# Four score blocks moved to the end of the loop before, in a two-layer gated cross-attention kernel

## The chip, the cores and the metric

The kernel runs on one core of one Trainium2 chip. The metric is the device time of one execution, in microseconds (us). Engines are named as in the profile: PE (matrix products), DVE (vectors), ACT (functions by table), POOL (general, also issues scattered transfers), SP (issues transfers). They run their own instruction streams and wait for one another by semaphores.

## The reference, cut to what matters

Sixty-four batches of 128 tokens with 128 features, each with a context of 120 tokens, pass two layers. A layer is gated cross-attention (16 heads of 64) and a gated mixture of experts. Cut from the reference:

```python
# layer 0, attention
f_q, f_k, f_v = project(x), project(ctx), project(ctx)    # layernorm, then @ W_in, 16 heads of 64
dots = einsum('bhnd,bhmd->bhnm', f_q, f_k)
attn = dots / (norm(f_q) * norm(f_k).T + 1e-8)            # cosine, no softmax
out = einsum('bhnm,bhmd->bhnd', attn, f_v) @ W_out + b_out
# layer 0, experts: sigmoid router, the best 2 of 8, and a shared one
probs = sigmoid(x @ Wr.T + rb);  scores, idx = top_k(probs, 2)
out = expert_shared(x) + sum over e of cw[..., e] * expert_e(x)     # silu(x Wg) * (x Wu), then Wd
# layer 1, attention: causal softmax of q k / 8 over the context, with padding mask
# layer 1, experts: 8 routed in 4 groups, 4 chosen, and a shared one
```

Each part is added to its input with a gate (tanh of a scalar for the attention and for the experts).

## The kernel before

Batches go in 16 groups of NB = 4. A table `SECTIONS` lists the program's sections and the stages in each; a stage has one function per engine (`t_...` on PE, `a_...` on ACT, `v_...` on DVE, `p_...` on POOL, `s_...` on SP), and `run_stages` writes the stages of a section on each engine in the table's order. So the order on an engine is written out by hand, and the engines are tied by counts of semaphores, which `At` works out from the table `RAISED`. A section with more than one trip is a loop.

The sections are: OPEN (weights, first group's projections), ATTN0 (a loop of 15: attention of group g, projections of group g+1, router and shared expert of group g, routed rows scattered to memory by expert), ROUTED (the last group, a table of expert blocks, pads of zeros), EXPERTS (72 blocks of 256 routed rows, loop), TURN (gather for group 0, projections of layer 1), and FIRST1, ATTN1, CLOSE for layer 1.

In ATTN0 the stages are N, L0B, L0A, F0K, Q, F0Y, W. What the steps of this text need:

- *L0B* is the attention of a group, in BLK = 16 score blocks s (a pair of heads for a batch half; 120 x 512 scores). PE makes the scores (`key_scores`, lines 1795 and 1796). The cosine's two lengths enter by logarithms: SP loads rows of them from memory (`load_logs`, line 547, `er<-scratch`, ring of RING = 8 buffers), ACT makes one function of them (line 1011), and DVE multiplies it with the scores (line 1272, a *weighted block*). Every second step PE forms an attention output (line 1776), DVE scales it by rows `ab` (line 1281, `oT`), and PE projects it (line 1785). At steps 5, 7, 11 and 13 DVE also normalises the next group's input: statistics of `x_in` and `c_in` (line 1158), later `xn_L0A` (line 1167), for which POOL supplies the reciprocal roots (lines 759 to 778).
- *F0K* turns keys (`turn_keys`, line 1739), ranks the router's eight probabilities on DVE (`router0`: lines 1487 to 1497, then `sel`, line 1512), and forms the hidden units of the shared expert (line 1566, `pT_hid`). `sel` also lets POOL scale the values (line 797) and add the bias to the input (line 809).
- *F0Y*: PE's down projection (line 2032) and its counts of rows per expert (lines 2039 to 2044), then on DVE `x2` (line 1570), the rows' places (`spot`, line 1573), the picks of the two best (lines 1578 and 1580), and `pos` (line 1586).
- *W*: SP stores `x2` and the positions (lines 614 to 617), POOL issues eight scatters (line 822), waits for them to land (line 825) and goes on to the next loop's norms.

In TURN, H loads a group's positions back (lines 665 to 667), DVE works out where its rows lie (line 1458 and after), POOL gathers (line 855); G adds up and norms; QA and QB turn the tiles and make, for each of eight tiles, a query, a key and a value product (lines 1700 to 1704), with the first four score blocks of layer 1.

## Time and profile before

| | |
|---|---|
| time, median of 3 runs | 2617.71 us (2615.17 to 2622.23) |
| the profiled execution's own time | 2615.97 us |
| its span, first to last instruction | 2614.4 us |
| PE busy | 2236.5 us (86%) |
| DVE busy | 1737.4 us (66%) |
| ACT busy | 1539.8 us (59%) |
| POOL busy | 1172.3 us (45%) |
| mean granted clock of PE | 0.927 |
| chain that ended last | PE 35%, issue 30%, POOL 18%, DVE 9%, DMA 4% |

The busy time of an engine is an average over sections with different limits; the chain follows back from the last instruction to what released each step, and "issue" in it is time in which an engine waited for nothing that the profile shows. The first section lasts until about 62 us, the loop ATTN0 to about 1109 us, ROUTED to 1176, EXPERTS to 1386, TURN to 1436, and layer 1 fills the rest.

### The profile page before, as it was taken

How to read it: one execution, taken by the hardware profiler on the slowest of the kernel's cores; microseconds unless marked ns; L12 is line 12 of the kernel's file. 1: busy time of each engine (PE TensorE's matmuls, PEld its weight loads, DVE VectorE, ACT ScalarE, POOL GpSimd, SP SyncE). 2: the span in 40 equal slices, each digit the busy share in tenths (PEclk: the TensorE clock that was granted, in tenths of full speed). 3: DMA queues.
4: the chain of work that ended last, by engine and by line, in shares of the span. 5: the costliest groups of instructions: out<-in, count | busy, mean ns of one | idle time of the engine just before them, and what ended most of it. 6: DMA issues, size and time to landing. Idle time of an engine off the chain costs nothing.

```text
span 2614.4 us, 59113 instructions
## 1 busy us (share of the span) xinstructions
PE 2236.5 (86%) x17770; PEld 1837.9 (70%) x17770; DVE 1737.4 (66%) x4077; ACT 1539.8 (59%) x4488; POOL 1172.3 (45%) x1375
## 2 busy tenths in 40 slices
PE   4688888888888888859995899999999999999996
PEld 2576676766677666738994777777777777777774
DVE  4567766677666777643333677787777777777873
ACT  4466666656666666613332767777666666677760
POOL 3244444444444444422223555555555555555541
PEclk9789989999988999979997999999999999999996
DMA  2643434443334433327873011111111111111121
GB/s 81 180 113 113 113 113 113 113 113 110 112 110 113 108 102 103 110 82 211 230 230 91 22 30 40 28 30 38 40 40 40 36 40 30 39 40 30 29 26 41
DMA packets 326350, 221.13 MB, mean 85 GB/s; under 512 B 31328, under 2 KB 303776, under 8 KB 326304
## 3 DMA queue, kind: packets, MB, share of 16 engines
q1 hardware_dynamic: 311936, 174.14, 24.3%
q0 software_dynamic: 14368, 46.42, 6.6%
q8 instruction: 23, 0.38, 0.1%
q14 instruction: 23, 0.19, 0.0%
HBM read 189.80 MB, written 34.22 MB: 86 GB/s over the span
## 4 chain that ended last, share of the span: by engine, by line
PE 35%; issue 30%; POOL 18%; DVE 9%; DMA 4%; ACT 1%; SPq 1%; POOLq 1%; DVEq 0%; ACTq 0%
POOL xs L822 5%; PE PD L1776 4%; PE PM L1785 4%; PE PA L1933 3%; POOL v_sb L797 3%; DMA ws<-cw_rows 3%; PE PD L2060 3%; POOL rst L761 2%; PE PA L2074 2%; PE PD L2074 2%; PE PD L1806 2%; DVE v_sb L1209 2%; POOL er L910 2%; PE PD L1700 2%; DVE xn_F L1167 1%
## 5 line engine op out<-in xcount | busy, mean ns | idle before, releaser
L910 POOL TENSOR_TENSOR er<-er,rrc 128x480 f32<-128x480 f32 x256 | 259.2, 1018 | 411.0 <-DVE rrc L1368 411.0
L1059 ACT ACTIVATE er<-er,nmx 128x120 f32<-128x120 f32 x1024 | 389.0, 384 | 58.0 <-DVE nmx L1325 57.3
L1011 ACT ACTIVATE er<-er,zk 120x128 f32<-120x128 f32 x1024 | 307.0, 387 | 145.9 <-DMA er<-scratch 145.5
L1776 PE MATMUL PD<-pT_hid,v_sb 120*64 120x128 f32 x3840 | 275.2, 290 | 58.6 <-DVE pT_hid L1272 42.5
L1776 PEld LDWEIGHTS PD<-pT_hid,v_sb 120*64 120x64 f32 x3840 | 218.8, 143 | 90.1 <-DVE pT_hid L1272 45.8
L797 POOL TENSOR_TENSOR v_sb<-v_sb,rkh 120x1024 f32<-120x1024 f32 x64 | 119.7, 1901 | 208.5 <-DVE sel L1512 199.1
L1059 ACT ACTIVATION_READ_ACCUMULATOR er<-er,nmx 128x1 f32 x1024 | 195.1, 191 | 0.0
L1272 DVE SCALAR_TENSOR_TENSOR pT_hid<-er,PD 120x512 f32<-120x512 f32 x256 | 163.3, 683 | 43.5 <-PE PD L1796 30.5
L1785 PE MATMUL PM<-wout_sb,oT 128*128 128x128 f32 x1024 | 153.3, 299 | 41.0 <-DVE oT L1281 40.6
L1304 DVE COPY v_sb<-PD 120x512 f32<-120x512 f32 x128 | 88.3, 692 | 134.5 <-PE PD L1704 132.8
L1321 DVE TENSOR_TENSOR er<-PD,mask_sum 128x480 f32<-128x480 f32 x256 | 164.4, 642 | 18.0 <-PE PD L1807 16.1
L1325 DVE TENSOR_REDUCE nmx<-er 128x4 f32<-128x480 f32 x256 | 167.2, 653 | 8.8
L1785 PEld LDWEIGHTS PM<-wout_sb,oT 128*128 128x128 f32 x1024 | 132.5, 204 | 57.1 <-DVE oT L1281 48.5
L1064 ACT ACTIVATE pT_hid<-PA 120x512 f32<-120x512 f32 x256 | 149.7, 586 | 38.7 <-PE PA L1933 37.3
L1806 PE MATMUL PD<-kT,qT 64*128 64x120 f32 x1024 | 151.3, 293 | 20.0 <-DVE oT L1363 18.4
L1806 PEld LDWEIGHTS PD<-kT,qT 64*128 64x128 f32 x1024 | 130.0, 197 | 51.6 <-issue 24.3
L1795 PE MATMUL PD<-qT,kT 64*120 64x128 f32 x1024 | 163.5, 310 | 0.7 <-ACT kT L989 0.7
L1796 PE MATMUL PD<-qT,kT 64*120 64x128 f32 x1024 | 163.5, 310 | 0.0
L1016 ACT ACTIVATE qT<-PA,bq_sb 128x512 f32<-128x512 f32 x128 | 88.1, 689 | 119.3 <-PE PA L1704 118.6
L1933 PE MATMUL PA<-ident,er 128*120 128x128 f32 x1024 | 157.5, 280 | 0.7 <-POOL er L910 0.7
L1795 PEld LDWEIGHTS PD<-qT,kT 64*120 64x120 f32 x1024 | 139.8, 207 | 19.9 <-issue 19.4
L1807 PE MATMUL PD<-kT,qT 64*128 64x120 f32 x1024 | 151.4, 293 | 0.0
(316 smaller groups left out, 6261.2 us busy)
## 6 DMA issues: line engine op xcount, KB each, us to landing
er<-scratch SPq DMA_DIRECT2D x256, 240.0 KB, 5.3
ab<-scratch SPq DMA_DIRECT2D x256, 128.0 KB
ws<-w_all POOLq DMA_DIRECT2D x74, 384.0 KB, 3.5
ws<-cw_rows SPq DMA_DIRECT2D x64, 256.0 KB, 5.0
xs_in<-xs SPq DMA_DIRECT2D x75, 128.0 KB, 3.4
ys<-ys_sb SPq DMA_DIRECT2D x74, 128.0 KB, 2.4
x_in<-x_kept SPq DMA_DIRECT2D x17, 256.0 KB, 2.6
x_in<-x SPq DMA_DIRECT2D x16, 256.0 KB, 3.1
```

What stands on the lines that cost most here:

```text
L797: pool.tensor_tensor(val, val, rkh[:, b * H:(b + 1) * H].unsqueeze(2).broadcast_to([SC, H, DH]), ALU.mult).then_inc(vs_ready, 1)
L910: pool.tensor_tensor(blk, blk, rrc[:, n % RING, :].unsqueeze(2).broadcast_to([128, HB, SC]), ALU.mult).then_inc(pnorm, 1)
L1011: last = nc.scalar.activation(row, row, ACT.Tanh, bias=zk[:, head:head + 1])
L1059: last = nc.scalar.activation(row, row, ACT.Exp, bias=nmx[:, n % RING, i:i + 1], scale=-1.0, accum_out=rsm[:, n % RING, i:i + 1])
L1321: nc.vector.tensor_tensor(blk, bank(at, job)[:, 0:HB * SC].rearrange("p (h k) -> p h k", h=HB), maskb[:, n * HB // H, :].unsqueeze(1).broa ...
L1325: nc.vector.tensor_reduce(nmx[:, n % RING, :], blk, AX_X, ALU.min).then_inc(rmax, 1)
L1776: last = pe.matmul(dst[64 * (i % 2):64 * (i % 2) + 64, (i // 2) * S:(i // 2 + 1) * S], v_sb[:, b, h * DH:(h + 1) * DH], pT[:, (2 * k + i % ...
L1785: last = pe.matmul(PM[:, b * D:(b + 1) * D], oT[:, k % 2, i, :], weights[:, 4 * half + i, :], start=(half == 0 and i == 0), stop=(half == ...
L1795: up = pe.matmul(even[0:SC, cols], kT[0:64, b, t, :], qT[0:64, t, b * S:(b + 1) * S], start=True, stop=True)
L1796: low = pe.matmul(odd[0:SC, cols], kT[64:128, b, t, :], qT[64:128, t, b * S:(b + 1) * S], start=True, stop=True)
L1806: up = pe.matmul(even[:, cols], qT[0:64, t, b * S:(b + 1) * S], kT[0:64, b, t, :], start=True, stop=True)
L1933: last = pe.transpose(dst[0:SC, i * S:(i + 1) * S], er[:, n % RING, i * SC:(i + 1) * SC], ident[:])
```

## The change

Six edits are made together.

1. A new stage LEAD holds the first LEAD = 4 score blocks of a group: their scores on PE, the functions on ACT, the weighted blocks on DVE, and the loads of rows for blocks 8 to 11 on SP. It stands at the end of the loop before (for group g+1, behind F0Y), and L0B begins at block 4. The helper `later` takes the moved jobs off the counts.
2. F0Y on DVE is split: a new stage P with the picks and the positions stands behind LEAD. The store of `x2` waits for `x2` alone.
3. The router's counts come from two matmuls with 32 columns in place of eight, and DVE makes a running sum over the four batches (`base_row`). The hidden units' products stand between the two halves of the ranking.
4. Key turns wait for the copies of their own batch, in place of all.
5. Of the eight pads of zeros, four are issued on SP and four on ACT.
6. The positions of group 0 and the loads of its context are moved from TURN to ROUTED. QA and QB give way to KV (the context's turn, all keys and values, ahead of G) and QS (queries and the first four score blocks, behind it).

```diff
...
-QM = 5
+LEAD = 4
...
-    "L0B": LN1 | {"xn1": NB, "tanh": BLK, "zq_in": 16 * BLK // RING, "ab_in": 32 * NB},
+    "L0B": LN1 | {"xn1": NB, "tanh": BLK - LEAD, "zq_in": 16 * BLK // RING, "ab_in": 32 * NB},
+    "LEAD": {"tanh": LEAD},
...
-    (1, [("N", 0), ("L0A", 0), ("KT", 0), ("Q", 0)]),
-    (G - 1, [("N", 1), ("L0B", 0), ("L0A", 1), ("F0K", 0), ("Q", 1), ("F0Y", 0), ("W", 0)]),
-    (1, [("L0B", G - 1), ("F0", G - 1), ("F0Y", G - 1), ("W", G - 1), ("RT", 0), ("XF", 0)]),
+    (1, [("N", 0), ("L0A", 0), ("KT", 0), ("Q", 0), ("LEAD", 0)]),
+    (G - 1, [("N", 1), ("L0B", 0), ("L0A", 1), ("F0K", 0), ("Q", 1), ("F0Y", 0), ("LEAD", 1), ("P", 0), ("W", 0)]),
+    (1, [("L0B", G - 1), ("F0", G - 1), ("F0Y", G - 1), ("P", G - 1), ("W", G - 1), ("RT", 0), ("XF", 0), ("H", 0), ("L", 0)]),
...
-    (1, [("XL", 0), ("H", 0), ("G", 0), ("H", 1), ("QA", 0), ("QB", 0)]),
-    (1, [("G", 1), ("H", 2), ("CF", 0)]),
-    (G - 2, [("G", 2), ("H", 3), ("C", 1)]),
+    (1, [("XL", 0), ("KV", 0), ("G", 0), ("H", 1), ("QS", 0)]),
+    (1, [("G", 1), ("L", 1), ("H", 2), ("CF", 0)]),
...
+def later(job):
+
+    return job - LEAD
...
+            def s_lead(g, at):
+                for n in range(LEAD):
+                    sp.wait_ge(d_done, at("d_done", s_job(n) + 1))
+                    load_logs(g, n + RING)
...
-                        if n < BLK:
-                            sp.wait_ge(d_done, at("d_done", s_job(n - RING) + 1))
+                        if RING + LEAD <= n < BLK:
+                            sp.wait_ge(d_done, at("d_done", later(s_job(n - RING)) + 1))
                             load_logs(g, n)
...
             def s_w(g, at):

-                sp.wait_ge(d_done, at("d_done"))
+                sp.wait_ge(d_done, at.latest("F0Y")("d_done", 1))
                 sp.dma_start(x2_kept[g], x2[:]).then_inc(kept, 16)
...
-                for e in range(E):
+                for e in range(E // 2):
...
             def p_h(g, at):
                 if at.section == TURN:
-                    if at.so_far("comb") == 0:
-                        pool.wait_ge(ys_last, 32)
-                        for k in range(X_RING):
-                            pool.wait_ge(ys_stored[k], 16 + 16 * XN // X_RING)
                     gather(at)

             def p_g(g, at):
                 if at.section == TURN:
+                    pool.wait_ge(ys_last, 32)
+                    for k in range(X_RING):
+                        pool.wait_ge(ys_stored[k], 16 + 16 * XN // X_RING)
+                    gather(At(ROUTED, len(SECTIONS[ROUTED][1]) - 2, 0))
                     for step in range(4):
                         combine(at, step)
                     p_ln(at, 7)
...
+            def a_rt(g, at):
+
+                act.wait_ge(table_ready, at("table", 17))
+                act.wait_ge(moved, 1 + G)
+                for e in range(E // 2, E):
+                    end = act.value_load(ends[0:1, e:e + 1], min_val=0, max_val=ROWS - XB)
+                    act.dma_start(xs[bass.ds(end, XB), :].rearrange("(r p) d -> p r d", r=2),
+                                  zeros[:].unsqueeze(1).broadcast_to([128, 2, D])).then_inc(padded, 16)
...
+            def a_kv(g, at):
+                inputs(at, 1, a_job(at, "C"))
+                for m in range(MT):
+                    keys1(at, m)
+
+            def a_qs(g, at):
+                inputs(at, 0, a_job(at, "X"))
+                for m in range(MT):
+                    queries(at, m)
...
+            def weighted(at, s, job, n):
+
+                dve.wait_ge(tanh_ready, at("tanh", n + 1))
+                nc.vector.scalar_tensor_tensor(pT[:, s % P_RING, :, :].rearrange("p h q -> p (h q)"),
+                                               er[0:SC, s % RING, :], 1.0, bank(at, job)[0:SC, :],
+                                               ALU.add, ALU.mult).then_inc(d_done, 1)
+
+            def v_lead(g, at):
+                dve.wait_ge(scaled, 3)
+                for s in range(LEAD):
+                    weighted(at, s, s_job(s), s)
...
-            def v_qa(g, at):
-                lower_parts(at)
+            def v_kv(g, at):
+                lower_c(at, a_job(at, "C"))
                 masks(at)
-                for j in range(QM - 2):
-                    values1(at, j, v1_job(j))
+                for j in range(2 * NB):
+                    values1(at, j, d_job(at, "V", j))
+
+            def v_qs(g, at):
+                lower_x(at, a_job(at, "X"))
+                dve.wait_ge(mask_ready, at("mask"))
+                for n in range(EARLY):
+                    masked_scores(at, n, d_job(at, "S", n))
...
-                router0(at)
+                router0(at, 0)
                 for half in range(2):
                     dve.wait_ge(a_done, at("a_done", g0_job(at, half) + 1))
                     nc.vector.tensor_tensor(hid[:, 0, half, :], bank(at, half), sg[:, half, :], ALU.mult).then_inc(d_done, 1)
+                router0(at, 1)
...
-                counts = bank(at, 1)
-                nc.vector.tensor_tensor(spot[:], counts[:, 0:NB * E].rearrange("p (b e) -> p b e", b=NB),
-                                        start_row[:].unsqueeze(1).broadcast_to([128, NB, E]), ALU.add).then_inc(place, 1)
-                dve.wait_ge(place, at("place", 1))
-                nc.vector.tensor_tensor(start_row[:], start_row[:], counts[:, NB * E:NB * E + E], ALU.add).then_inc(d_done, 1)
+                of_batch = bank(at, 1)[:, NB * E:2 * NB * E].rearrange("p (b e) -> p b e", b=NB)
+                for b in range(1, NB):
+                    if b > 1:
+                        dve.wait_ge(place, at("place", b - 1))
+                    nc.vector.tensor_tensor(base_row[:, b, :], base_row[:, b - 1, :], of_batch[:, b - 1, :], ALU.add).then_inc(place, 1)
+                dve.wait_ge(place, at("place", NB - 1))
+                nc.vector.tensor_tensor(spot[:], bank(at, 1)[:, 0:NB * E].rearrange("p (b e) -> p b e", b=NB), base_row[:],
+                                        ALU.add).then_inc(place, 1)
+                dve.wait_ge(place, at("place", NB))
+                nc.vector.tensor_tensor(start_row, base_row[:, NB - 1, :], of_batch[:, NB - 1, :], ALU.add).then_inc(d_done, 1)
+
+            def v_p(g, at):
+                dve.wait_ge(d_done, at.latest("F0Y")("d_done", 2))
                 for k in range(2):
                     nc.vector.scalar_tensor_tensor(pick[:, k, :, :].rearrange("p b e -> p (b e)"), flat(rank), float(k), flat(spot),
                                                    ALU.is_equal, ALU.mult).then_inc(place, 1)
                     nc.vector.scalar_tensor_tensor(pick[:, 2 + k, :, :].rearrange("p b e -> p (b e)"), flat(rank), float(k), flat(prob),
                                                    ALU.is_equal, ALU.mult).then_inc(place, 1)
-                dve.wait_ge(place, at("place", 5))
+                dve.wait_ge(place, at("place", 4))
                 nc.vector.tensor_reduce(picked[:].rearrange("p k b -> p (k b)"), pick[:].rearrange("p k b e -> p (k b) e"),
                                         AX_X, ALU.add).then_inc(place, 1)
-                dve.wait_ge(place, at("place", 6))
+                dve.wait_ge(place, at("place", 5))
                 nc.vector.tensor_copy(pos[:].rearrange("p (k b) -> p k b", k=2), picked[:, 0:2, :]).then_inc(place, 1)
                 nc.vector.tensor_scalar(sc[:], picked[:, 2:4, :], gates[:, 2:3], None, ALU.mult).then_inc(place, 1)
-                dve.wait_ge(d_done, at("d_done", 2))
-                nc.vector.tensor_copy(held[:], start_row[:, 0:1]).then_inc(place, 1)
...
+                pe.wait_ge(d_done, at.latest("L0A")("d_done", 2 * b + 2))
...
+            def t_lead(g, at):
+                pe.wait_ge(scaled, 3)
+                pe.wait_ge(a_done, at("a_done"))
+                for s in range(0, LEAD, 2):
+                    key_scores(s // 2, d_bank(at, s_job(s)), d_bank(at, s_job(s + 1)))
...
+            def t_kv(g, at):
                 pe.wait_ge(craw_loaded, at("craw_in"))
+                turn_tiles(at, a_job(at, "C"), c_raw, SC, SC)
+                for m in range(MT):
+                    project_keys(at, m, at("hi", 1) if m == 0 else None, at("lo", 1))
+                    values(at, d_job(at, "V", m), (wv_hi, wv_lo), m)
+
+            def t_qs(g, at):
                 pe.wait_ge(xn2_ready, at("xn2"))
-                turn_tiles(at, 0, xn["L1"], 128, S)
-                turn_tiles(at, 1, c_raw, SC, SC)
-                project_in(at, range(QM))
-
-            def t_qb(g, at):
-                project_in(at, range(QM, MT))
-                for j in (2 * NB - 2, 2 * NB - 1):
-                    values(at, v1_job(j), (wv_hi, wv_lo), j)
-                even, odd = d_bank(at, s1_job(2)), d_bank(at, s1_job(3))
-                pe.wait_ge(a_done, at("a_done", A_JOBS["QB"]))
-                query_scores(1, even, odd)
-
-            def project_pair(at, m, job, lo):
+                turn_tiles(at, a_job(at, "X"), xn["L1"], 128, S)
+                for m in range(MT):
+                    project_queries(at, m, at("hi", 1) if m == 0 else None, at("lo", 1))
+                for k in range(EARLY // 2):
+                    even, odd = d_bank(at, d_job(at, "S", 2 * k)), d_bank(at, d_job(at, "S", 2 * k + 1))
+                    pe.wait_ge(a_done, at("a_done", a_job(at, "Q", 4 * k + 3) + 1))
+                    query_scores(k, even, odd)
...
-                pe.matmul(dst[:, 0:NB * E], earlier[:], flat_sel, start=True, stop=False, skip_group_check=True)
-                for d in range(1, NB):
-                    pe.matmul(dst[:, d * E:NB * E], ones[:], flat_sel[:, 0:(NB - d) * E], start=False, stop=(d == NB - 1),
-                              skip_group_check=True)
-                for b in range(NB):
-                    last = pe.matmul(dst[:, NB * E:NB * E + E], ones[:], flat_sel[:, b * E:(b + 1) * E], start=(b == 0),
-                                     stop=(b == NB - 1), skip_group_check=True)
-                last.then_inc(d_full, 1)
+                pe.matmul(dst[:, 0:NB * E], earlier[:], flat_sel, start=True, stop=True)
+                pe.matmul(dst[:, NB * E:2 * NB * E], ones[:], flat_sel, start=True, stop=True).then_inc(d_full, 1)
...
```

On SP, at the end of the loop ATTN0, before: the stores of `x2`, scores and positions, then the branch to the loop's top.

```order
L614 DMA x_kept<-x 128x512
L615 ISA
L616 ISA
L616 DMA sc_kept<-sc 128x8
L617 DMA pos_kept<-picked 128x8
L210 REGISTER_ALU
L210 COMPARE_AND_BRANCH
```

On SP, at the top of that loop, before (`er<-scratch` loads a block's rows of logarithms; four such loads stand there):

```order
L542 DMA x_in<-x 128x4x128
L543 ISA
L543 DMA c_in<-ctx_in 120x4x128
L608 ISA
L547 ISA
L547 DMA er<-scratch 120x4x128
```

On SP, at the end of the loop, after the change (the last two of the four loads, then the stores):

```order
L604 REGISTER_ALU
L548 ISA
L548 DMA er<-scratch 120x4x128
L619 REGISTER_ALU
L620 ISA
L620 DMA x_kept<-x 128x512
L621 ISA
L622 ISA
L622 DMA sc_kept<-sc 128x8
L623 DMA pos_kept<-picked 128x8
L220 REGISTER_ALU
L220 COMPARE_AND_BRANCH
```

The four loads moved from behind the next inputs to a place ahead of the stores, and by that ahead of the inputs at the loop's top.

On DVE, at the end of the loop, before (`pick` the two best rows, `pos` their places; L1272, a weighted block, begins the next trip):

```order
L1580 SCALAR_TENSOR_TENSOR pick<-rank,prob 128x32
L1578 SCALAR_TENSOR_TENSOR pick<-rank,spot 128x32
L1580 SCALAR_TENSOR_TENSOR pick<-rank,prob 128x32
L1582 REGISTER_ALU
L1583 TENSOR_REDUCE picked<-pick 128x16
L1585 REGISTER_ALU
L1586 CAST pos<-picked 128x8
L1587 TENSOR_SCALAR sc<-picked,gates 128x8
L1589 COPY held<-start_row 128x1
L210 REGISTER_ALU
L210 COMPARE_AND_BRANCH
L1272 SCALAR_TENSOR_TENSOR pT_hid<-er,PD 120x512 x4
```

On DVE, at the end of the loop, after the change (L1304 is a weighted block, the last two of four; L1628 and L1630 are the picks):

```order
L1304 SCALAR_TENSOR_TENSOR pT_hid<-er,PD 120x512
L1303 REGISTER_ALU
L1179 REGISTER_ALU
L1304 SCALAR_TENSOR_TENSOR pT_hid<-er,PD 120x512
L1628 SCALAR_TENSOR_TENSOR pick<-rank,spot 128x32
L1630 SCALAR_TENSOR_TENSOR pick<-rank,prob 128x32
L1628 SCALAR_TENSOR_TENSOR pick<-rank,spot 128x32
L1630 SCALAR_TENSOR_TENSOR pick<-rank,prob 128x32
L1632 REGISTER_ALU
L1633 TENSOR_REDUCE picked<-pick 128x16
L1635 REGISTER_ALU
L1636 CAST pos<-picked 128x8
```

The weighted blocks moved from behind the branch to a place ahead of the picks.

On DVE, around the ranking, before (`pT_hid<-PD,oT` are the hidden units of the shared expert):

```order
L1512 TENSOR_SCALAR sel<-rank 128x32
L1565 REGISTER_ALU
L1152 REGISTER_ALU
L1566 TENSOR_TENSOR pT_hid<-PD,oT 128x512
L1565 REGISTER_ALU
L1152 REGISTER_ALU
L1566 TENSOR_TENSOR pT_hid<-PD,oT 128x512
```

On DVE, around the ranking, after the change (`cmp_a` and `cmp_b` are its comparisons, L1607 the hidden units):

```order
L1607 TENSOR_TENSOR pT_hid<-PD,oT 128x512
L1606 REGISTER_ALU
L1179 REGISTER_ALU
L1607 TENSOR_TENSOR pT_hid<-PD,oT 128x512
L1529 REGISTER_ALU
L1530 TENSOR_TENSOR cmp_b<-cmp_b,before 128x256
L1531 REGISTER_ALU
L1532 TENSOR_TENSOR cmp_a<-cmp_a,cmp_b 128x256
L1534 REGISTER_ALU
L1535 TENSOR_REDUCE rank<-cmp_a 128x32
L1536 REGISTER_ALU
L1547 TENSOR_SCALAR sel<-rank 128x32
```

The two products of hidden units moved ahead of the second half of the ranking and of `sel`, on which POOL waits.

## Rows read from the trace of the kernel before

**Rows 1.** the page: lines of the chain that ended last; the masked score blocks' group

```profile
POOL xs L822 5%; PE PD L1776 4%; PE PM L1785 4%; PE PA L1933 3%; POOL v_sb L797 3%; DMA ws<-cw_rows 3%; PE PD L2060 3%; POOL rst L761 2%; PE PA L2074 2%; PE PD L2074 2%; PE PD L1806 2%; DVE v_sb L1209 2%; POOL er L910 2%; PE PD L1700 2%; DVE xn_F L1167 1%
...
L1321 DVE TENSOR_TENSOR er<-PD,mask_sum 128x480 f32<-128x480 f32 x256 | 164.4, 642 | 18.0 <-PE PD L1807 16.1
```

**Rows 2.** waits, 150 to 1090 us: engine, line, releaser; total us, times, longest

```profile
POOL passed L825 <- DMA xs<-xn_F,pos: 59.8, 14, 5.0
...
PE PA L1739 <- DVE v_sb L1209: 30.7, 14, 2.2
...
DVE xn_L0A L1167 <- POOL rst L778: 11.8, 12, 1.6
```

**Rows 3.** timeline, POOL, 413 to 446 us: start, duration, engine, line, operation

```profile
416.58 7.48 POOL L797 TENSOR_TENSOR v_sb<-v_sb,rkh 120x1024 f32<-120x1024 f32 x4 [13.40 <-DVE sel L1512]
424.01 1.26 POOL L809 TENSOR_TENSOR x<-x_in,bias_sb 128x512 f32<-128x512 f32 x1
426.32 0.19 POOL L819 TENSOR_TENSOR passed<-zeros 128x1 f32<-128x1 f32 x1 [1.05 <-DVE held L1589]
...
441.07 0.19 POOL L825 TENSOR_TENSOR passed<-zeros 128x1 f32<-128x1 f32 x1 [4.49 <-DMA xs<-xn_F,pos]
```

**Rows 4.** timeline, DVE, 413 to 455 us

```profile
416.34 1.29 DVE L1566 TENSOR_TENSOR pT_hid<-PD,oT 128x512 f32<-128x512 f32 x2
...
423.41 0.69 DVE L1578 SCALAR_TENSOR_TENSOR pick<-rank,spot 128x32 f32<-128x32 f32 x1
424.03 1.30 DVE L1580 SCALAR_TENSOR_TENSOR pick<-rank,prob 128x32 f32<-128x32 f32 x1
425.25 0.18 DVE L1578 SCALAR_TENSOR_TENSOR pick<-rank,spot 128x32 f32<-128x32 f32 x1
...
426.55 2.48 DVE L1272 SCALAR_TENSOR_TENSOR pT_hid<-er,PD 120x512 f32<-120x512 f32 x4 [0.30 <-issue]
429.91 0.69 DVE L1281 TENSOR_TENSOR oT<-PD,ab 128x512 f32<-128x512 f32 x1 [0.88 <-PE PD L1776]
...
444.95 1.12 DVE L1167 TENSOR_SCALAR xn_L0A<-x_in,mv,rst 128x128 f32<-128x128 f32 x4 [1.06 <-POOL rst L778]
```

**Rows 5.** timeline, SP's issues and ACT, 413 to 455 us

```profile
429.24 2.17 SPq L547 DMA_DIRECT2D er<-scratch  x4
...
434.38 7.34 ACT L1011 ACTIVATE er<-er,zk 120x128 f32<-120x128 f32 x24 [6.12 <-DMA er<-scratch]
```

**Rows 6.** windows: busy us of each engine, granted clock, DMA share, GB/s

```profile
426.00:430.00 4.00, 2.12 (x18) 1.79 (x20) 2.82 (x8) 2.26 (x8) 2.90 (x4) 0.74 0.44 133
1414.00:1422.00 8.00, 7.53 (x23) 5.78 (x24) 3.47 (x10) 4.36 (x8) 4.93 (x6) 0.55 0.12 34
```

**Rows 7.** timeline, last group and padding: POOL, SP, PE, 1140 to 1180 us

```profile
1161.39 0.19 POOL L825 TENSOR_TENSOR passed<-zeros 128x1 f32<-128x1 f32 x1 [1.33 <-DMA xs<-xn_F,pos]
...
1162.66 8.44 SPq L625 DMA_DIRECT2D xs<-zeros  x8
...
1175.73 0.66 PE L2052 MATMUL PA<-ident,xs_in 128*128 128x128 f32 x2 [15.17 <-DMA xs_in<-xs]
```

**Rows 8.** timeline, turn between the layers, 1380 to 1443 us, five engines

```profile
1388.78 0.36 SPq L665 DMA_DIRECT2D posg<-pos_kept  x1
...
1393.76 0.18 POOL L852 TENSOR_TENSOR passed<-zeros 128x1 f32<-128x1 f32 x1 [9.69 <-DVE pos_y L1466]
...
1413.25 1.11 DVE L1167 TENSOR_SCALAR xn_L<-x,mv,rst 128x128 f32<-128x128 f32 x4 [1.44 <-POOL rst L761]
...
1414.47 1.09 PE L1677 MATMUL PA<-ident,xn_L 128*128 128x128 f32 x4 [28.63 <-issue]
...
1423.52 0.39 PE L1700 MATMUL PA<-xT,wq_hi 128*128 128x512 f32 x1
...
1425.55 0.39 PE L1700 MATMUL PA<-xT,wq_hi 128*128 128x512 f32 x1
...
1436.44 0.40 ACT L1059 ACTIVATE er<-er,nmx 128x120 f32<-128x120 f32 x1
```

185 lines of the change are left out of this document (86 added, 99 removed).

## The prediction

> **What bounds the kernel now.** I read the page first. In its chain of waits the line with the largest share is no matmul but POOL's scatter of routed rows, `xs L822`, and POOL's `v_sb L797` and `rst L761` stand beside it [rows 1]. So PE is busy for most of the span, yet in the loop over the first layer (15 iterations; the one from 414 us is read here as the pattern) something else ends first. The waits of that loop say what [rows 2]: VectorE (DVE) waits for POOL's `rst L778` 12 times, nearly once an iteration, and POOL before that waits 59.8 / 14 = 4.3 us an iteration for its own scatters to land.
>
> The timeline shows the chain [rows 3, 4]. DVE's `sel` frees POOL at 416.58: 7.48 us on the values, then 1.26 us on `x`, ending at 425.27. The positions are done only then: the pick of 424.03 takes 1.30 us, the one at 425.25 takes 0.18. They release POOL at 426.32, 1.05 us behind its last multiply. Eight scatters follow until 436.58 (441.07 less its wait), then 4.49 us until they have landed, then the small operations of the norm, and at 444.95 DVE normalises the next group's input `xn_L0A`, 1.06 us late. From the positions to there it is 18.6 us of POOL and DMA in series, and the next group's projections hang on it. I take this as the bound of the loop: an edit counts where it moves this chain.
>
> **The change, part by part.**
>
> *The router's order.* The two products of hidden units (1.29 us) now stand ahead of the second half of the ranking, so `sel` comes 1.29 us later, 0.07 more for the seam: POOL's last multiply ends 1.36 us later, at 426.63. In exchange the products start about as much sooner (I take 1.6), and with them PE's down projection, `x`, the counts and the score blocks.
>
> *The rotation.* The first four weighted blocks (2.48 us from 426.55) stand ahead of the position picks, which held 423.41 to 426.5, instead of behind them: 1.6 + 3.1 = 4.7 us sooner, at 421.8. The picks follow at 424.3, while POOL still multiplies. A pick that meets POOL takes 1.30 us, one that does not 0.18; the weighted blocks, with one operand in PSUM, take 0.62 each [rows 4]. So the picks end about 1.0 us behind POOL's last multiply again, and the positions at 427.7, **+1.36**. The Trainium skill ("SBUF — State Buffer", section "Who interferes with whom") says that a DVE instruction with two SBUF inputs contends with a GpSimd instruction that reads SBUF, and one with a single SBUF input does not. By that rule the rotation buys the positions nothing; the trace agrees with 1.30 against 0.18 us.
>
> *The four loads.* The logarithms' rows of blocks 8 to 11 are issued at 429.24 before, behind the stores and the next inputs, so that they move among the scatters, and ACT idles 6.12 us for them [rows 5]. Now they go out as each block frees its buffer, from about 422.4. From 426 to 430 the DMA engines are under half busy [rows 6]: there is room ahead of the scatters. The scatters' wait has these bounds: 1.33 us for the last group's, which nothing disturbs, and 5.0 for the loop's longest [rows 2, 7]. I take 2.5, a little nearer to the quiet row than to the mean of 4.3, since the loads are what goes: −1.8. With +1.36 the chain keeps −0.45, **say −0.5 us an iteration**. On SP, the store of `x` and the two input loads wait behind these four issues of 0.54 us. The inputs then land 1 to 3 us after DVE first wants their statistics; that is covered, because POOL takes up the norm only when the scatters have landed, some ten microseconds on. Without that cover it would be those 1 to 3 us an iteration.
>
> *What is late next.* If the chain got free, DVE's own string would end the iteration. It starts at `oT` of 429.91, which needs POOL's scaled values of the first batch (1.36 later) and the weighted blocks (4.7 sooner); I work it out as 2.0 us sooner. So **−2.0** is the best an iteration can give, and **+1.36** the worst without a new collision. There are 14 full transitions: −28, −7, +19.
>
> *Seams.* The key turns wait for their batch's copies only. PE's wait is 30.7 / 14 = 2.2 us each [rows 2], but DVE and ACT pass squared norms to and fro behind it and end later: 0, at best −0.3 each (−4). *Opening:* the four issues of 0.54 us now stand ahead of the first loop's inputs, +2.2 if that binds; the earlier weighted blocks give up to −2.0 there as above; I take −0.5.
>
> *Last group and padding.* The last group's attention has no next input and no norm chain, so DVE's own −2.0 nearly holds there: −1.7 (0 to −2). SP issues the eight pads of zeros in 8.44 us, then the rows' loads, and PE waits 15.17 us for these [rows 7]. Four pads on ACT's queue, which is idle there, take 4.2 us off. The Trainium skill ("DMA: Bandwidth & Descriptors", section "Issuing engines are not separate DMA queues") says that transfers started by any engine run on the same 16 DMA engines, and a second issuer saves only the time of issue. By that rule the whole gain is issue time, at most 4.2. I take −3.5 (0 to −4.2), because the pads' landing shows too.
>
> *The turn between the layers* is the largest term. PE ends the experts at 1385.84 and stands still for 28.63 us, to 1414.47 [rows 8]. In that hole the first group's positions are reloaded, POOL starts the gather at 1393.76, adds up, and the norm feeds `xn_L` at 1413.25; then PE does 8 queries, 8 keys and 8 values, and the first exponential starts at 1436.44.
> (a) The positions are now worked out before the experts, so the gather starts when the last rows have landed. SP's next load was let go by the same landing, at 1388.78: −5.0.
> (b) The context's turn, keys and values need no gather and fill the hole. Query, key and value take 2.03 us (from 1423.52 to 1425.55), so the 16 products are 16 × 0.68 = 10.9 us at full clock, 22 at half; the hole up to the new `xn_L` at 1408.3 is also 22 us. They are hidden: −10.9.
> (c) The early scores' mask and maximum (0.64 us the mask [rows 1], the maximum taken alike) lay beside products and now stand behind the queries, with 0.3 us of scores: +1.6.
> Together **−14.3**. PE's granted clock over 1414 to 1422 was 0.55 [rows 6], so it was at its lower level, 1.2 GHz, for 7.2 of those 8 us, behind the idle hole. If it stays at the higher one because the keys ran before, four queries cost 0.68 less each: −17. If half of (b) is not hidden: −9.
>
> **Sum.** −7 (loop) − 1.7 − 3.5 − 0.5 − 14.3 = −27.0. The profiled execution took 2615.97 us (span 2614.4): 2589. It stands 1.7 below the median of 2617.71, so 2590.7, rounded to **2590**.
>
> **The rivals.**
> 1. *The rotation pays in full.* The scatters land in 1.33 us, the chain frees, DVE's −2.0 applies: −28 − 20 = −48, **2569**. For it: the quiet row exists, and ACT's 6.12 us go. Against it: the positions come 1.36 us later.
> 2. *The chain only shifts.* The scatters' wait stays: +19 − 20 = −1, **2616**. For it: the wait may be the scatters' own writing, not the loads. Against it: 1.33 in the quiet row.
> 3. *The chain lengthens.* The four loads and the inputs behind them fall on the scatters themselves, and these wait 2 us longer, 6.3. (1.36 + 2) × 14 = +47, − 20: **2645**. It decides from +1.4 us an iteration, where loop and gains cancel. Against it: the engines have room at 426 to 430, and the loop's longest wait is 5.0.
> 4. *The turn gives −9*, all else as forecast: **2596**.
>
> **How the numbers follow.** Forecast with rival 4, 0.56; rival 1, 0.20; rival 2, 0.16; rival 3, 0.08. A measurement of this kernel can tell about 0.3%, 7.9 us, from no change. Faster needs under 2609.8: forecast and rival 1 (0.76) and the lower side of rival 2 (0.02), 0.78. Within 0.3% is the rest of rival 2, 0.14. Slower is rival 3, 0.08. For eight in ten I leave out rival 3, most of the upper half of rival 2 and little below rival 1: 2566 (rival 1 with the turn at −17) to 2614 (rival 2 with small gains elsewhere). The forecast's own range is 2580 to 2602.
>
> **What would show it.** Right: POOL's wait for its scatters is 2 to 3 us in the loop instead of 4.3; the positions still come 1.0 us behind POOL's last multiply; ACT's wait of 6.12 is gone; an iteration is about 0.5 us shorter; in the turn PE shows keys and values in the hole, and the first exponential starts 14 us sooner after the last expert. Wrong: a wait for the scatters of 4.3 or more, positions that come early although POOL still multiplies, a wait for `x_in` that outlasts the scatters, or an exponential less than 9 us sooner.

## The result, and the profile after

The changed kernel takes 2609.44 us (median of 17 runs, 2602.54 to 2615.3) against 2619.88 us before (17 runs beside them). The ratio is 0.9964, 95% interval 0.9954 to 0.9973: it is 7 to 12 us faster, where 27 were forecast, and 2609.4 lies inside the range only because the range reached into the second rival. The forecast is wrong in size. The profiled execution took 2606.93 us. One run of e4 below fell into a slower state (3174.65 us, granted clock 0.643); its ratio leaves that run out, and without it e4's median is 2611.62 instead of 2611.84.

From the page of the changed kernel: the span, then the chain that ended last, by engine and by line.

```profile
span 2605.3 us, 58817 instructions
...
PE 31%; issue 30%; POOL 19%; DVE 9%; ACT 5%; DMA 4%; SPq 1%; POOLq 1%; DVEq 0%; ACTq 0%
POOL xs L828 5%; PE PD L1824 4%; PE PM L1833 4%; POOL v_sb L803 3%; PE PA L1985 3%; POOL rst L767 3%; PE PD L2105 2%; PE PA L2119 2%; PE PD L2119 2%; DMA ws<-cw_rows 2%; PE PD L1854 2%; POOL er L916 2%; PE PD L1748 1%; DVE nw L1239 1%; DVE v_sb L1244 1%
```

POOL's scatters still lead the chain, with 5%, as in [rows 1]: by these rounded shares, nothing was taken off it.

Where the 9.1 us of span (2614.4 to 2605.3) came from is read from starts in both timelines. The cuts are: the stores of the query logarithms (one a group), the end of POOL's last wait for scatters, PE's first turn of routed rows, the end of PE's last expert, the first exponential of layer 1. The 58.7 us ahead of the first cut grew by 0.2.

| section | before | after | difference | forecast |
|---|---|---|---|---|
| first group to second | 84.21 | 86.75 | +2.5 | −0.5 |
| the next 14 groups | 945.91 | 948.63 | +2.7 | −7 |
| last group to its scatters' landing | 72.57 | 71.79 | −0.8 | −1.7 |
| pads and rows to PE | 14.34 | 15.41 | +1.1 | −3.5 |
| experts | 210.11 | 209.31 | −0.8 | 0 |
| last expert to first exponential | 50.60 | 36.75 | −13.9 | −14.3 |
| the rest | 1178.0 | 1177.8 | −0.2 | 0 |

The turn between the layers gave what was forecast. The loop, the opening and the pads did not. The waits of the loop after, 150 to 1090 us (engine, line, releaser: total us, times, longest):

```profile
PE PM L1833 <- DVE oT L1323: 86.0, 35, 3.9
DVE stats L1185 <- DMA x_in<-x: 60.1, 14, 5.8
...
POOL passed L831 <- DMA xs<-xn_F,pos: 36.4, 14, 3.4
```

POOL's wait for its scatters is 36.4 / 14 = 2.6 us where it was 4.3 [rows 2]. In its place stands a wait that the kernel before does not have in this stretch: DVE waits 60.1 / 14 = 4.3 us an iteration for the next group's input, and PE waits 86.0 us for DVE's attention outputs. In the kernel before, PE's wait was a quarter of that:

```profile
PE PM L1785 <- DVE oT L1281: 21.2, 23, 2.3
```

The next rows show one iteration after the change. Moments in an iteration are counted from the start of DVE's instruction that makes the router's probabilities (`prob`): 416.20 us here, 413.77 in the iteration of [rows 4]. First DVE:

```profile
422.61 0.69 DVE L1304 SCALAR_TENSOR_TENSOR pT_hid<-er,PD 120x512 f32<-120x512 f32 x1 [0.45 <-ACT er L1024]
...
426.29 0.69 DVE L1304 SCALAR_TENSOR_TENSOR pT_hid<-er,PD 120x512 f32<-120x512 f32 x1 [0.48 <-ACT er L1024]
...
427.52 1.30 DVE L1630 SCALAR_TENSOR_TENSOR pick<-rank,prob 128x32 f32<-128x32 f32 x1
428.75 0.18 DVE L1628 SCALAR_TENSOR_TENSOR pick<-rank,spot 128x32 f32<-128x32 f32 x1
...
435.87 0.87 DVE L1185 BATCH_NORM_STATS2 stats<-x_in 128x6 f32<-128x128 f32 x4 [4.01 <-DMA x_in<-x]
...
447.07 1.11 DVE L1194 TENSOR_SCALAR xn_L0A<-x_in,mv,rst 128x128 f32<-128x128 f32 x4
```

The weighted blocks run from 422.61, one pick meets POOL for 1.30 us and the next takes 0.18, as in [rows 4]. Then DVE stops at the statistics of `x_in` for 4.01 us. At 447.07 it normalises `xn_L0A` with no wait, because it comes late itself. POOL and SP in the same iteration:

```profile
427.51 1.27 POOL L815 TENSOR_TENSOR x<-x_in,bias_sb 128x512 f32<-128x512 f32 x1
429.76 0.19 POOL L825 TENSOR_TENSOR passed<-zeros 128x1 f32<-128x1 f32 x1 [0.99 <-DVE sc L1637]
...
442.79 0.19 POOL L831 TENSOR_TENSOR passed<-zeros 128x1 f32<-128x1 f32 x1 [2.77 <-DMA xs<-xn_F,pos]
...
446.43 0.20 POOL L784 TENSOR_TENSOR rst<-rst 128x4 f32<-128x4 f32 x1
```

```profile
426.70 2.20 SPq L548 DMA_DIRECT2D er<-scratch  x4
...
431.49 0.41 SPq L543 DMA_DIRECT2D x_in<-x  x1
```

POOL's last multiply ends at 428.78, the positions release it 0.98 us later, its root is ready at 446.63. The inputs go out at 431.49, behind the four loads and behind the positions' stores. The next rows are windows: the stretch and its length, the busy time of PE, its weight loads, DVE, ACT and POOL, then the granted clock, the DMA share and GB/s.

```profile
431.20:434.20 3.00, 3.00 (x29) 2.55 (x29) 0.66 (x2) 3.00 (x11) 2.10 (x3) 0.64 1.05 324
434.20:437.20 3.00, 1.39 (x14) 1.11 (x12) 1.29 (x10) 2.73 (x10) 2.39 (x3) 0.80 0.95 233
437.20:440.20 3.00, 2.36 (x20) 2.21 (x22) 2.97 (x13) 1.06 (x4) 2.21 (x3) 0.77 0.83 255
440.20:443.20 3.00, 3.00 (x29) 2.54 (x26) 1.23 (x3) 1.39 (x5) 0.28 (x2) 0.66 0.75 223
```

The low clock of the first window is not the input's doing: at the same place (428.78 to 431.78) the kernel before shows 0.58, and in both PE had little to do in the three microseconds ahead of it (0.48 us of work here, 0.90 before). What the wait adds comes behind it. PE is busy for 1.39 of 3 us in the second window, and runs at 0.77 and 0.66 in the next two, where the kernel before shows 1.00.

The same moments for all runs but e4 and e10, whose edits lie outside the loop. Each is a median over the iterations of the start in the timeline, in us after the probabilities. "First block" is the first weighted block, "positions" the moment at which they release POOL:

| run | first block | positions | input at DVE (wait) | scatters landed (wait) | `xn_L0A` (wait) | last `oT` ends |
|---|---|---|---|---|---|---|
| before | 12.7 | 12.5 | 19.2 (0) | 27.1 (4.3) | 31.0 (1.0) | 40.3 |
| after | 6.5 | 13.6 | 19.7 (4.0) | 26.5 (2.7) | 31.0 (0.2) | 40.6 |
| e1 | 6.6 | 13.6 | 21.3 (0) | 28.1 (4.2) | 32.0 (3.8) | 43.3 |
| e2 | 6.5 | 13.6 | 21.7 (0) | 27.6 (3.8) | 31.5 (0) | 37.9 |
| e3 | 6.4 | 13.6 | 18.3 (2.6) | 28.5 (4.7) | 33.3 (0) | 43.0 |
| e5 | 12.7 | 12.5 | 22.7 (0) | 27.2 (4.5) | 33.2 (0) | 39.6 |
| e7 | 7.7 | 12.6 | 20.2 (4.9) | 25.5 (2.3) | 31.8 (0) | 41.4 |
| e8 | 6.4 | 13.6 | 19.7 (4.1) | 26.5 (2.6) | 34.0 (0) | 40.4 |
| e11 | 6.6 | 13.6 | 21.1 (0) | 28.2 (4.3) | 36.1 (0) | 42.5 |
| e12 | 6.6 | 13.6 | 24.8 (0) | 27.6 (3.8) | 31.5 (0.4) | 37.8 |

### The profile page after: what moved, and what is told of

Its sections match the earlier page's. It is cut to its first block, busy times and chain, and to the rows that moved or that the text cites. A ratio compares the mean times of both kernels' runs of the same rounds, so it can differ in the third digit from the quotient of the medians.

```text
span 2605.3 us, 58817 instructions
## 1 busy us (share of the span) xinstructions
PE 2198.6 (84%) x17578; PEld 1801.7 (69%) x17578; DVE 1733.6 (67%) x4109; ACT 1540.2 (59%) x4488; POOL 1172.2 (45%) x1375
## 4 chain that ended last, share of the span: by engine, by line
PE 31%; issue 30%; POOL 19%; DVE 9%; ACT 5%; DMA 4%; SPq 1%; POOLq 1%; DVEq 0%; ACTq 0%
POOL xs L828 5%; PE PD L1824 4%; PE PM L1833 4%; POOL v_sb L803 3%; PE PA L1985 3%; POOL rst L767 3%; PE PD L2105 2%; PE PA L2119 2%; PE PD L2119 2%; DMA ws<-cw_rows 2%; PE PD L1854 2%; POOL er L916 2%; PE PD L1748 1%; DVE nw L1239 1%; DVE v_sb L1244 1%
## 5 line engine op out<-in xcount | busy, mean ns | idle before, releaser
L1824 PE MATMUL PD<-pT_hid,v_sb 120*64 120x128 f32 x3840 | 283.8, 296 | 43.9 <-DVE pT_hid L1304 25.8
L1824 PEld LDWEIGHTS PD<-pT_hid,v_sb 120*64 120x64 f32 x3840 | 225.7, 147 | 76.3 <-DVE pT_hid L1304 27.9
L1833 PE MATMUL PM<-wout_sb,oT 128*128 128x128 f32 x1024 | 161.2, 309 | 111.7 <-DVE oT L1323 111.7
L1833 PEld LDWEIGHTS PM<-wout_sb,oT 128*128 128x128 f32 x1024 | 138.7, 212 | 127.4 <-DVE oT L1323 116.4
L1304 DVE SCALAR_TENSOR_TENSOR pT_hid<-er,PD 120x512 f32<-120x512 f32 x256 | 167.0, 683 | 64.9 <-ACT er L1024 40.3
L1854 PE MATMUL PD<-kT,qT 64*128 64x120 f32 x1024 | 147.9, 289 | 22.2 <-DVE oT L1401 18.9
L861 POOL DMA_INDIRECT ab<-ys,pos_y x136 | 130.5, 959 | 43.1 <-issue 43.1
```

Source lines behind the costliest of these rows:

```text
L1304: nc.vector.scalar_tensor_tensor(pT[:, s % P_RING, :, :].rearrange("p h q -> p (h q)"), er[0:SC, s % RING, :], 1.0, bank(at, job)[0:SC, :] ...
L1824: last = pe.matmul(dst[64 * (i % 2):64 * (i % 2) + 64, (i // 2) * S:(i // 2 + 1) * S], v_sb[:, b, h * DH:(h + 1) * DH], pT[:, (2 * k + i % ...
L1833: last = pe.matmul(PM[:, b * D:(b + 1) * D], oT[:, k % 2, i, :], weights[:, 4 * half + i, :], start=(half == 0 and i == 0), stop=(half == ...
L1854: up = pe.matmul(even[:, cols], qT[0:64, t, b * S:(b + 1) * S], kT[0:64, b, t, :], start=True, stop=True)
```

## The experiments

The steps of L0B at which DVE takes the statistics of `x_in` and `c_in` and makes their norms are one tuple, (5, 7, 11, 13). Several runs change only that.

**e1: statistics later.**

```diff
-                        if s in (5, 7, 11, 13) and at.section == ATTN0:
-                            input_norms(at.before(), (5, 7, 11, 13).index(s))
+                        if s in (7, 9, 11, 13) and at.section == ATTN0:
+                            input_norms(at.before(), (7, 9, 11, 13).index(s))
```

> The changed kernel, with DVE taking the next input's statistics one pair of steps later (steps 7 and 9 in place of 5 and 7); the norms stay at 11 and 13. Theory A, the late input: in the changed kernel DVE stands 60.1 / 14 = 4.3 us an iteration at the statistics of x_in, and its attention outputs and weighted blocks stand in order behind that; this took what the rotation gave. Moved one pair later (3.2 us) the wait falls to 1 to 2 us and POOL's rst binds at xn_L0A: 0.4 to 0.6 us an iteration, 2600 to 2604 against 2609.4. Theory B, the order itself: the wait is idle time that another limit (PE or the scatters) would fill: no change, 2608 to 2611.

Measured: 2632.67 us (ratio to before 1.0048, 1.0035 to 1.0060): 23 us slower than the changed kernel (its profiled execution took 2643.13). Both theories missed. The waits of the loop and two windows of one iteration (probabilities at 430.37):

```profile
POOL passed L831 <- DMA xs<-xn_F,pos: 58.0, 14, 4.9
...
DVE xn_L0A L1194 <- POOL rst L784: 48.7, 13, 4.6
```

```profile
460.37:463.37 3.00, 0.24 (x2) 0.24 (x3) 2.01 (x6) 0.00 (x0) 2.05 (x4) 1.00 0.00 0
463.37:466.37 3.00, 3.00 (x22) 2.78 (x23) 1.93 (x6) 0.00 (x0) 0.00 (x0) 0.52 0.27 80
```

The wait for `x_in` is gone, and POOL's wait for its scatters is back at 4.1 us, with the four loads still ahead of them. DVE now waits 3.7 us at `xn_L0A` for POOL. The reading: the wait for the input had held DVE, and with it the later loads of rows, off the scatters. Between the first scatter's issue and the end of the last one's, SP issues 7 loads of rows in the changed kernel and 9 in e1 (medians); in all kernels here the scatters wait 2.3 to 2.7 us where 6 or 7 loads fall in that stretch, and 3.8 to 4.7 where 9 or 10 do. No run changes these loads alone. Without the hold the chain of [rows 3, 4] is whole again, and about 1.0 us later than before, as its positions are. That is rival 2, the chain that only shifts. The last `oT` ends 3.0 us later than before, so the chain is not all. PE stood in 460.37 to 463.37 (0.24 us busy) and runs at 0.52 in the next window, mostly its lower level, where the kernel before shows 1.00; that this makes the other 2 us is a reading, not a test.

**e2: statistics and norms later.** The same edit with (7, 9, 13, 15).

> The changed kernel, with the next input's statistics at steps 7 and 9 and its two norms at steps 13 and 15 in place of 5, 7, 11 and 13. Theory A: neither the input nor POOL's chain of scatters then stands in front of DVE's string, and the iteration falls by the 2.0 us that the prediction called the best, and a little more: 2575 to 2590. Theory B: another limit holds: 2606 to 2611. If only the input's wait mattered and the chain did not, the same as the run with the statistics alone moved.

Measured: **2566.87 us** (ratio 0.9796, 0.9783 to 0.9809), 42.6 us faster than the changed kernel. An iteration takes 65.05 us (14 from the second store) against 67.76 after and 67.56 before.

```profile
POOL passed L831 <- DMA xs<-xn_F,pos: 54.2, 15, 4.5
...
DVE xn_L0A L1194 <- POOL rst L784: 2.2, 5, 0.8
DVE stats L1185 <- DMA x_in<-x: 2.0, 1, 2.0
```

POOL still waits for its scatters, 3.6 us a time, but nothing waits for POOL: `xn_L0A` 2.2 us in all, the input once. The time lies past theory A's range on the fast side. Together with e1 it shows what theory A's forecast for e1 had left out: both waits have to go. This version beats both kernels.

**e8: norms later, statistics as they were.** The tuple (5, 7, 13, 15).

> The changed kernel, with the norms at steps 13 and 15 and the statistics left at 5 and 7. It parts the two waits. If the wait for x_in (4.3 us an iteration) costs by itself, this run is slower than the one with both moved (2566.9) by 1 to 4 us an iteration, 2581 to 2620. If only the chain of scatters cost, it is as fast, 2565 to 2570.

Measured: 2593.45 us (0.9907, 0.9892 to 0.9923).

```profile
DVE stats L1185 <- DMA x_in<-x: 58.3, 14, 5.5
...
POOL passed L831 <- DMA xs<-xn_F,pos: 36.9, 14, 3.7
```

With the norms out of the way, the wait for `x_in` costs 26.6 us (2593.45 − 2566.87), 1.8 us an iteration of its 4.2. Each wait can hold the loop by itself: without the one for the input (e1) DVE stands 3.7 us for the norm, without the one for the norm (e8) 4.2 us for the input.

**e3: the four loads behind the inputs again.**

```diff
             def s_lead(g, at):
-                for n in range(LEAD):
-                    sp.wait_ge(d_done, at("d_done", s_job(n) + 1))
-                    load_logs(g, n + RING)
+                pass
...
-                        if RING + LEAD <= n < BLK:
+                        if n < BLK:
```

> The changed kernel, with the four loads of logarithms' rows back behind the next inputs, as before the change; all else as changed. Theory A with the loads as what makes the input late: DVE's wait for x_in falls from 4.3 us to 2 to 3, the first iteration's from 23.5 to about 18, POOL's wait for its scatters rises from 2.6 to 3.5 or more, and the time lies 3 to 9 us below the changed kernel, 2600 to 2606. If the input is late because its own issue stands behind the positions' stores, the wait stays at 3.5 us or more in the loop, and the time within 3 us.

Measured: 2629.41 us (1.0039, 1.0026 to 1.0052), 20 us slower than the changed kernel; expected was faster. The wait for `x_in` fell, to 2.6 us, as expected, and the scatters' wait rose to 4.7; but ACT's longest wait for these rows in an iteration is 5.3 us again (2.3 after, medians). The loads of `ab` stand behind the four, and DVE now waits 4.1 us an iteration for `ab`, where it waited 0.9.

**e11: the same, with (7, 9, 13, 15).**

> The changed kernel with the statistics at 7 and 9 and the norms at 13 and 15 (2566.9), and the four loads of logarithms' rows back behind the next inputs. It asks how much of the 27.7 us that the rotation gives with the norms moved (2608.5 less 2566.9 less 13.9 of the turn) comes from the loads ahead of the stores. If the loads carry it, as 20 us in the run with the early norms suggest: 2585 to 2595. If the order on DVE and PE carries it and the loads are hidden once nothing waits: 2567 to 2572.

Measured: 2630.43 us (1.0046, 1.0033 to 1.0060): 63.6 us slower than e2, more than twice the most that was expected.

```profile
437.26 0.41 SPq L543 DMA_DIRECT2D x_in<-x  x1
...
438.63 2.46 SPq L548 DMA_DIRECT2D er<-scratch  x4
...
443.12 4.78 ACT L1022 ACTIVATE er<-er,zk 120x128 f32<-120x128 f32 x16 [5.06 <-DMA er<-scratch]
...
447.38 0.69 DVE L1321 TENSOR_TENSOR oT<-PD,ab 128x512 f32<-128x512 f32 x1 [2.74 <-DMA ab<-scratch]
```

The order of the rows is SP, SP, ACT, DVE. The loads go out at 438.63, behind the inputs, which are behind the positions; ACT waits 5.06 us for them and DVE later 2.74 us for `ab`. With the four loads behind the inputs the changed kernel is slower than the one before, wherever the norms stand (2629.4 and 2630.4).

**e5: the kernel before with (7, 9, 13, 15).**

> The kernel before, with the statistics at steps 7 and 9 and the norms at 13 and 15 (the same move as in the run that took the changed kernel to 2566.9). Theory C, the chain of scatters: POOL's rst at 31.0 us after the probabilities is what both kernels stand at, and only the move of the norms lets go of it; then the kernel before gains from the move too, at least the 1.0 us an iteration that DVE waits there, 2590 to 2605; and what is left between this run and the changed kernel with the same move (2566.9), less the 14 us of the turn, is the worth of the rotation once the chain is out of the way. Theory D, the rotation needs the move and the move needs the rotation: the kernel before gains nothing, 2615 to 2621.

Measured: 2608.51 us (0.9960, 0.9946 to 0.9975), 11.4 us faster than before; that is above theory C's bounds and below theory D's.

```profile
ACT er L1011 <- DMA er<-scratch: 116.3, 57, 6.4
...
POOL passed L825 <- DMA xs<-xn_F,pos: 62.2, 14, 4.8
```

The chain did bind before, by something under 1 us an iteration, and behind it stands ACT's wait for rows (116.3 us, longest 6.4). Less the 13.9 us of the turn, the other edits are worth 2608.51 − 2566.87 − 13.9 = 27.7 us once the norms stand later, 2.0 us an iteration. No run parts the rotation from the new counts and the key turns (edits 3 and 4).

**e7: the ranking ahead of the hidden units again.**

```diff
-                router0(at, 0)
-                for half in range(2):
...
-                router0(at, 1)
+                router0(at, 0)
+                router0(at, 1)
+                for half in range(2):
...
```

> The changed kernel, with the whole ranking ahead of the hidden units again, as before the change. POOL is freed 1.2 us sooner, its last multiply ends sooner, and the positions, the scatters, the stores and the inputs that stand behind the positions' stores come 1.0 us sooner. Theory C: the iteration follows by 0.7 to 1.0 us, 10 to 14 us in all, 2595 to 2600. If PE's down projection, 1.3 us later by this order, is what the blocks wait for: 2607 to 2612.

Measured: 2609.0 us (0.9962, 0.9948 to 0.9976), the same as the changed kernel.

```profile
DVE stats L1185 <- DMA x_in<-x: 69.3, 14, 6.0
...
POOL passed L831 <- DMA xs<-xn_F,pos: 33.7, 14, 3.4
```

The positions come 1.0 us sooner and the scatters wait 2.4 us, yet the input lands 0.5 us later (20.2 after the probabilities). Its issue no longer follows the positions. It stands on SP behind the four loads, which begin at 10.9 instead of 10.6, and behind the stores, and goes out at 15.8 instead of 15.4. Theory C fell: the positions alone do not move the iteration.

**e12: statistics and norms at (9, 11, 13, 15).**

> The changed kernel with statistics and norms at steps 9, 11, 13 and 15. In the run with 7, 9, 13 and 15 no wait for the input and none for the norm is left, so if these two were all that stood in DVE's way, one more step brings nothing: 2564 to 2570. If POOL's chain, which then begins at the statistics, becomes late for the norm at step 13: slower, 2575 or more.

Measured: 2566.46 us (0.9796, 0.9783 to 0.9810), the same as e2: with the two waits gone another step brings nothing.

**e4: all pads on SP.**

```diff
-                for e in range(E // 2):
+                for e in range(E):
...
-                for e in range(E // 2, E):
+                for e in range(E, E):
```

> The changed kernel, with all eight pads of zeros on SP again. The prediction's reading (issue time of SP binds) gives 3.5 us more, 2613. The reading from the two traces (the DMA engines are full, share 1.02 to 1.05, while the pads move, whoever issues them, and PE waited 1.1 us longer after the split) gives the same time or 1 us less, 2608 to 2609.5; the span from the end of POOL's scatters' wait to PE's first turn of rows is then 14.3 us instead of 15.4.

Measured: 2611.84 us (0.9971, 0.9959 to 0.9984), not told apart from the changed kernel by the time. The stretch from the scatters' landing to PE's first turn of rows is 14.13 us. In the twelve traces by their queues: 14.34, 14.13 and 14.26 with one queue, 13.3 to 15.4 with two, their median 13.8. By these medians the split is worth about 0.5 us; the 15.41 of the profiled change is the worst of its kind.

**e10: keys and values behind group 0's norm on DVE.**

```diff
-    (1, [("XL", 0), ("KV", 0), ("G", 0), ("H", 1), ("QS", 0)]),
+    (1, [("XL", 0), ("G", 0), ("KV", 0), ("H", 1), ("QS", 0)]),
```

> The changed kernel, with DVE's part of the context's keys and values ordered behind group 0's norm in the turn, so that PE's 16 products find nothing to work on in the hole. The turn's gain of 13.9 us in the trace (50.60 to 36.75 us from the last expert to the first exponential) was put down to 4.7 of an earlier gather, and the rest to hidden keys and values. If so the turn lasts 10 to 13 us longer, 47 to 50 us, and the time is 2619 to 2623. If the keys and values are cheap wherever they stand, less than 5 us.

Measured: 2619.21 us (0.9999, 0.9986 to 1.0011), 9.8 us slower than the changed kernel; the turn takes 46.5 us instead of 36.75.

```profile
1409.34 1.11 DVE L1194 TENSOR_SCALAR xn_L<-x,mv,rst 128x128 f32<-128x128 f32 x4 [1.44 <-POOL rst L767]
1410.37 0.65 DVE L1230 TENSOR_TENSOR cT_lo_all<-er,cT_all 128x480 fp32r<-128x480 f32 x1
...
1411.88 0.66 ACT L1035 ACTIVATE kT<-PA,bk_sb 128x480 f32<-128x480 f32 x1 [23.12 <-PE PA L1752]
...
1433.76 0.40 ACT L1076 ACTIVATE er<-er,nmx 128x120 f32<-128x120 f32 x1 [0.54 <-DVE nmx L1363]
```

The rows are DVE, DVE, ACT, ACT: `xn_L` at 1409.34, the context's lower parts only behind it, the first key at 1411.88. Hiding the products is 9.7 us of the turn's 13.9.

## Why the prediction was wrong, step by step

*The bound.* Right that the chain of scatters held an iteration before: e5 lets go of it and gains, and e1 brings it back, later by the positions' delay. It was not the only bound: e5 gains no more than 11 us, and ACT's wait for rows remains there (116.3 us). The prediction named ACT's wait only as something that goes; in the change its longest is 3.5 us instead of 6.5, but its total in the loop is 106.9 us, where it was 109.5.

*The positions.* Forecast 1.36 us later, 1.0 behind POOL's last multiply; measured 1.06 later, 0.98 behind. The rule of the Trainium skill ("SBUF — State Buffer", "Who interferes with whom") held again: the pick at 427.52 beside POOL's add took 1.30 us, the next 0.18.

*The scatters' wait.* Forecast 2.5, measured 2.6, and that was luck. The step said that the four loads leave the scatters. In e1 and e2 these loads are as early, and the wait is 4.1 and 3.6: four loads have left the stretch of the scatters' issue, but 9 stand in it, where 10 stood before, since others move up. The wait is short where DVE stands for the input with the four loads early: 2.3 to 2.7 in the change, e4, e7, e8 and e10. So without the wait that the prediction left out, its −1.8 would not have come either.

*The cover of the input: the step that failed.* "The inputs then land 1 to 3 us after DVE first wants their statistics; that is covered, because POOL takes up the norm only when the scatters have landed, some ten microseconds on." POOL is covered, DVE is not: attention outputs and weighted blocks stand in order behind the statistics. DVE came there 3.5 us sooner than before, and the input landed 0.5 us after the moment at which DVE had taken it up without a wait. The input's issue is at 15.4 against 14.0 us after the probabilities: the four loads begin at 10.6, not at the forecast 8.6, because SP still issues the group's first rows until 10.4, and the stores follow. In e3, without the four loads in front, the input goes out at 15.1 and lands at 18.3; in the change it takes from 15.4 to 19.7. The wait is 4.0 us and took back the whole advance: the last `oT` ends at 40.6 against 40.3. That it costs time by itself is what e8 shows, 26.6 us. The text priced the lost cover too low, "1 to 3 us an iteration", and left it out of the sum. With −7 so replaced by the measured +2.7, the loop accounts for 9.7 us of the miss.

*The best case.* The −2.0 us an iteration was meant against the kernel before. Against that kernel e2 gains 2.5 (67.56 less 65.05), with the norms moved too; against e5, with the same norms, it gains 2.0. The loss named as the rival's, +1.36, is what e1 shows as about 1.0 at the norm, with 2 us more behind it. The number for the best case was near; the condition for it, both waits gone, was not in the text.

*The opening.* The same wait: DVE stands 23.54 us for the first loop's input, where 18.09 before, behind the four issues.

```profile
96.87 0.87 DVE L1185 BATCH_NORM_STATS2 stats<-x_in 128x6 f32<-128x128 f32 x4 [23.54 <-DMA x_in<-x]
```

The prediction's +2.2 "if that binds" was about the right price (measured +2.5) for a step taken at −0.5. The opening varies, 84.7 to 90.4 us over the traces of the rotated kernels, and what makes it vary is open.

*The pads.* Taken at −3.5, worth about −0.5. The rows after, and SP's wait for the pads to land, before (line 630) and after (line 636):

```profile
1167.33 4.25 SPq L631 DMA_DIRECT2D xs<-zeros  x4
...
1181.48 0.66 PE L2097 MATMUL PA<-ident,xs_in 128*128 128x128 f32 x2 [16.24 <-DMA xs_in<-xs]
```

```profile
SPq L630 <- DMA xs<-zeros: 1.4, 1, 1.4
SPq L636 <- DMA xs<-zeros: 6.7, 1, 6.7
```

```profile
1171.00:1173.00 2.00, 0.00 (x0) 0.00 (x0) 0.00 (x0) 0.00 (x0) 0.00 (x0) 0.50 1.02 365
1173.00:1175.00 2.00, 0.00 (x0) 0.00 (x0) 0.00 (x0) 0.00 (x0) 0.00 (x0) 0.50 1.04 347
```

SP now spends 4.25 us on the issue, but then waits 6.7 us, where it waited 1.4, for the pads to land before it loads rows, and PE still waits 16.24. Between 1171 and 1175 the DMA engines are full (1.02, 1.04): the pads and POOL's three expert weights (384 KB each) move there, whoever issues. The rule of the Trainium skill that the prediction cited ("DMA: Bandwidth & Descriptors", "Issuing engines are not separate DMA queues") gave 4.2 only as an upper end; what failed here is that issue time was read as the time on the path.

*The turn.* Forecast −5.0 for the gather, −10.9 + 1.6 for the products, −14.3 in all; measured −13.9. The rows, PE, PE, POOL, DVE and ACT, answer to [rows 8]:

```profile
1388.84 1.95 PE L2105 MATMUL PD<-ws,pT_hid 128*128 128x128 f32 x16
...
1414.66 1.12 PE L1725 MATMUL PA<-ident,xn_L 128*128 128x128 f32 x4 [11.06 <-DVE xn_L L1194]
...
1394.41 0.18 POOL L858 TENSOR_TENSOR passed<-zeros 128x1 f32<-128x1 f32 x1 [5.40 <-DMA ys<-ys_sb]
...
1413.49 1.12 DVE L1194 TENSOR_SCALAR xn_L<-x,mv,rst 128x128 f32<-128x128 f32 x4 [1.44 <-POOL rst L767]
...
1427.54 0.40 ACT L1076 ACTIVATE er<-er,nmx 128x120 f32<-128x120 f32 x1 [0.54 <-DVE nmx L1363]
```

The last expert ends at 1390.79. The gather's release follows 3.62 us behind it (7.92 before), `xn_L` 22.70 (27.41 before: −4.7), the first exponential 36.75 (50.60 before). The forecast holds here by its mechanism: e10 gives the hidden products 9.7, forecast −10.9 + 1.6 = −9.3.

Of the 17.9 us between the forecast −27.0 and the span's −9.1, the loop holds 9.7, the pads 4.6 in this trace, the opening 3.0, the last group 0.9; the other sections take back 0.4.

**What stays open.** Why the changed kernel without its early loads (e11) is so much slower than the kernel before with the same norms (e5): 36 us with the turn counted. ACT's wait for rows is in both (5.2 and 5.7 us the longest of an iteration). What differs in the loop is DVE's wait for `ab`, in e11 and then in e5:

```profile
DVE oT L1321 <- DMA ab<-scratch: 60.4, 28, 5.2
...
DVE oT L1281 <- DMA ab<-scratch: 24.4, 24, 2.9
```

In e11 the loads of `ab` go out 1.0 us later than in e5 (18.9 against 17.9 us after the probabilities), behind the later positions. The second `oT` still starts 1.9 us sooner than in e5. The third waits 3.3 us for `ab` (0.5 in e5) and starts 0.9 us later. PE, which stood idle for it, then takes 2.08 and 1.77 us for the next projection and attention output, where the pair behind these takes 1.16 and 1.09, at a granted clock of 0.60 from 449.15 to 452.15; the fourth `oT` starts 2.5 us later than in e5, which is the difference of an iteration (medians, 69.3 against 66.8). So the traces put the loss at the wait for `ab` and the clock behind it; no run moves these loads alone. What makes the opening vary, and what edits 3 and 4 are worth, is open too.

## What to carry to other kernels

A transfer that feeds an engine with in-order work is not covered by another engine that is late for the same result: ask what stands behind the waiting instruction on its own engine. When two waits can each hold a loop, taking away one can show harm (e1, +23 us) or a part of the gain (e8, −16 us), and only taking away both shows the whole (e2, −43 us); move the consumer of a late result to just ahead of its use, here by two numbers in a tuple, before trying to make the result earlier. Before a queue is split, see whether the transfers or their issue fill the time.
